# Interleaved routing chains, and the output bias moved into spare rows of a correction stack, in a two-layer adapter and expert kernel

### Which function is being tuned?

```python
# layer 0
h = x @ W0.T + bias0 + 0.5 * (x @ A0[label0]) @ B0.T          # per sequence
logits = h @ route_w.T                                         # 8 experts
weight = one_hot(argmax(logits)) * max(logits)                 # top 1
x = x + sum_e weight[e] * (h @ A[e].T) @ Bw[e].T
# layer 1
h = x @ W1 + (x @ A1[label1]) @ B1[label1]                     # per sequence
probs = softmax(h @ W_router.T)                                # top 2 of 8, then made to sum to 1
lora = 2 * sum_e combine[e] * (h @ A_stack[e].T) @ B_stack[e].T
out = x + (h @ W_base.T + b_base) + lora                       # x: the input of layer 1
```

### What was edited?

Three things change. The routing chains of VectorE for layer 1 of pair p and for layer 0 of pair q are written interleaved, each step waiting only for its own predecessor, where before each step waited for the one just issued; the second layer-1 chain is interleaved with the sums and low parts of `x1`. The bias `b_base` is no longer broadcast to 128 partitions and added by VectorE: it is loaded as one row, split into a high and a low part (ScalarE, VectorE), and two transfers put these into two spare rows of `g1_stack` for all sequences, where `u1` holds ones. The finished accumulators are then copied to `y` by ScalarE (the last half by VectorE). `turn_gated0` of pair 0 also comes two calls earlier.

```diff
+    PASS_SLOT = (1, 2, 5)
+    BIAS_SLOT = (0, 4)
...
+        b_base_n = y[0:1, 2, :]
+        b_base_s = [y[0:1, h, :].bitcast(F32R) for h in range(2)]
...
-            sp.dma_start(b_base_all[:, :], b_base.rearrange("(a n) -> a n", a=1).to_broadcast([P, D])).then_inc(b_base_in, 16)
+            sp.dma_start(b_base_n, b_base.rearrange("(a n) -> a n", a=1)).then_inc(b_base_in, 16)
...
             sp.wait_ge(zeroed, Z_G1_STACK)
+            for h, ready in enumerate((b_base_high, b_base_low)):
+                sp.wait_ge(ready, 1)
+                sp.dma_start(g1_stack[BIAS_SLOT[h]:BIAS_SLOT[h] + 1, :, SIDE:NCAT].bitcast(F32),
+                             b_base_s[h].bitcast(F32).unsqueeze(1).to_broadcast([1, B, D])
+                             ).then_inc(bias_stacked, 16)
             for k, (a, b) in enumerate(BLOCKS):
                 sp.wait_ge(*low_of(F_G1 + k))
                 for n, (_, part) in enumerate(PASSES):
-                    sp.dma_start(g1_stack[n:P:SLOTS, :, a:b].bitcast(F32), g1[part][:, a:b].bitcast(F32)
+                    sp.dma_start(g1_stack[PASS_SLOT[n]:P:SLOTS, :, a:b].bitcast(F32), g1[part][:, a:b].bitcast(F32)
                                  ).then_inc(g1_stacked[k], 16)
...
 # GpSimd
+            pool.wait_ge(zeroed, Z_U1)
+            for at in BIAS_SLOT:
+                pool.memset(u1[:, :, 0:1, at:at + 1].bitcast(F32), 1.0).then_inc(ones_set, 1)
...
 # TensorE, pair 0
                     pe.wait_ge(g1_stacked[0], 16 * len(PASSES))
+                    pe.wait_ge(bias_stacked, 16 * len(BIAS_SLOT))
                 turn_u0(q, 0)
                 turn_u0(q, 1)
                 adapt_side1(p, 0)
...
                     turn_u1(p, 1)
+                    turn_gated0(q, 0)
+                    turn_gated0(q, 1)
                     adapt_base1(p, 0)
                     base1(p, 1, early)
                     adapt_side1(p, 1)
-                    turn_gated0(q, 0)
-                    turn_gated0(q, 1)
                     ffn1(p, 0)
...
 # ScalarE
+            def copy_y(p, side):
+                t = 2 * p + side
+                if t == B - 1:
+                    act.wait_ge(y_filled, t + 1)
+                    copy(y[:, y_slot(t), 0:HB], base_part(t)[:, 0, :]).then_inc(y_ready, 1)
+                    return
+                act.wait_ge(y_filled, t + 1)
+                if p > 0:
+                    act.wait_ge(stored[side], 16 * p)
+                copy(y[:, side, :].rearrange("p (a b) -> p a b", a=2), base_part(t)).then_inc(y_ready, 1)
...
+            act.wait_ge(b_base_in, 16)
+            copy(b_base_s[HIGH], b_base_n).then_inc(b_base_high, 1)
             copy(exp_b1_s[HIGH][:, :], exp_b_n[:, 1, :], scale=SCALE_FFN1).then_inc(exp_b1_high, 1)
             high_x1(0, 0)
...
                 copy_u0t(q, 1)
+                if p > 0:
+                    copy_y(p - 1, 1)
                 exp1(p, 0)
...
                 high_gated0(q, 1)
+                copy_y(p, 0)
                 high_x1(q, 0)
...
 # VectorE
+            def route1_and_0(p, q):
+                best = best1(p, 0)
+                below1(p, 0, best)
+                at = best1_at(p, 0, best)
+                best_a = best0(q, 0)
+                firsts = first1(0, at)
+                best_b = best0(q, 1)
+                chose = choose1(0, firsts)
+                at_a = best0_at(0, best_a)
+                weighed = weigh1(p, 0, chose)
+                at_b = best0_at(1, best_b)
+                inverted = invert1(0, weighed)
+                weighed_a = weigh0(0, at_a)
+                gate_1(p, 0, inverted)
+                weighed_b = weigh0(1, at_b)
+                gate_0(0, weighed_a)
+                gate_0(1, weighed_b)
+
+            def route1_and_x1(p, q):
+                sum_x1(q, 0)
+                sum_x1(q, 1)
+                best = best1(p, 1)
+                low_x1(q, 0)
+                below1(p, 1, best)
+                at = best1_at(p, 1, best)
+                low_x1(q, 1)
+                chose = choose1(1, first1(1, at))
+                gate1(p, 1, chose)
...
             sum_m1(3, 0)
             sum_m1(3, 1)
+            dve.wait_ge(b_base_high, 1)
+            low(b_base_s[LOW], b_base_n, b_base_s[HIGH]).then_inc(b_base_low, 1)
             dve.wait_ge(exp_b1_high, 1)
...
-                    sum_y(p - 1, 1)
-                route1(p, 0)
-                if p == 0:
-                    low_u1(p, 1)
-                    route0(q, 0)
-                    route0(q, 1)
-                else:
-                    route0(q, 0)
-                    route0(q, 1)
-                    low_u1(p, 1)
+                route1_and_0(p, q)
+                low_u1(p, 1)
                 low_gated1(p, 0)
                 low_gated0(q, 0)
                 low_gated0(q, 1)
-                sum_y(p, 0)
-                sum_x1(q, 0)
-                sum_x1(q, 1)
-                low_x1(q, 0)
-                low_x1(q, 1)
-                route1(p, 1)
+                route1_and_x1(p, q)
```

More of the change, by code:

```diff
@@ L52, in adaln_ffn_kernel @@
     SLOTS = P // R1
-    U1 = len(PASSES)
+    PASS_SLOT = (1, 2, 5)
+    BIAS_SLOT = (0, 4)
     NW = NCAT + D
@@ L77, in adaln_ffn_kernel @@
         cat1_w1_n = sb("cat1_w1_n", [P, KC, NW])
-        b_base_all = sb("b_base_all", [P, D])
         labels_n = sb("labels_n", [1, 2, B], I32)
@@ L151, in adaln_ffn_kernel @@
         nought_ready = sem("nought_ready")
+        b_base_high, b_base_low, bias_stacked, ones_set, last_y_ready = (
+            sem(n) for n in ("b_base_high", "b_base_low", "bias_stacked", "ones_set", "last_y_ready"))
         labels_in, exp_b_in, b_base_in, lora1_gathered, w1_rest_in = (
@@ L270, in _ @@
                     for a, b in ((0, HB), (HB, D)) if t == B - 1 else ((0, D),):
-                        sp.wait_ge(y_ready, t + 1 + a // HB)
+                        if a == 0:
+                            sp.wait_ge(y_ready, t + 1)
+                        else:
+                            sp.wait_ge(last_y_ready, 1)
                         sp.dma_start(out[t, :, a:b], y[:, y_slot(t), a:b]).then_inc(stored[side], 16)
@@ L499, in turn_u1 @@
                 pe.wait_ge(u1_low, 2 * p + side + 1)
+                if p == 0 and side == 0:
+                    pe.wait_ge(ones_set, len(BIAS_SLOT))
                 turn(bank_x1_u1[:, side * P:(side + 1) * P],
@@ L689, in high_u1 @@
                 at = U1_AT[side]
-                copy(u1[:, side, :, 0:U1 - 1], acc_of(2 * p + side)[:, at:at + R1].unsqueeze(2).to_broadcast([P, R1, U1 - 1])
-                     ).then_inc(u1_high, 1)
+                copy(u1[:, side, :, PASS_SLOT[0]:PASS_SLOT[1] + 1],
+                     acc_of(2 * p + side)[:, at:at + R1].unsqueeze(2).to_broadcast([P, R1, 2])).then_inc(u1_high, 1)
             def copy_u1t(p, side):
@@ L784, in _ @@
             high_gated1(p, 1)
+            copy_y(p, 0)
+            copy_y(p, 1)
         @block.vector
@@ L795, in _, with marked @@
             steps = [0]
-            def finished(ins):
+            def marked(ins):
                 steps[0] += 1
                 ins.then_inc(dve_step, 1)
-                dve.wait_ge(dve_step, steps[0])
+                return steps[0]
             def low_w1(n, chunks, a, b):
@@ L819, in sum_m1, with after, scores0, best0 @@
                                   diag[:, at + a:at + b], ALU.add).then_inc(prep_low, 1)
-            def route0(q, side):
-                scores = bank_l0[side][:, ER:SIDE]
-                dve.wait_ge(l0_ready, 2 * q + side + 1)
[L824 to L828, removed]
+            def after(step):
+                dve.wait_ge(dve_step, step)
+            def scores0(side):
+                return bank_l0[side][:, ER:SIDE]
+            def best0(q, side):
+                dve.wait_ge(l0_ready, 2 * q + side + 1)
+                return marked(dve.max(top0[:, side, :], scores0(side)))
+            def best0_at(side, best):
+                after(best)
+                return marked(dve.max_index(top0_at[:, side, :], top0[:, side, :], scores0(side)))
+            def weigh0(side, at):
+                after(at)
+                return marked(dve.scalar_tensor_tensor(out=gate0[:, side, :], in0=expert_no[:, :],
+                                                       scalar=top0_at[:, side, 0:1], in1=scores0(side),
+                                                       op0=ALU.is_equal, op1=ALU.mult))
+            def gate_0(side, weighed):
+                after(weighed)
                 dve.tensor_tensor(gated0[:, side, :].rearrange("p (e r) -> p e r", e=E),
@@ L832, in route0 @@
                                   ).then_inc(gated0_ready, 1)
+            def route0(q):
+                best = [best0(q, side) for side in range(2)]
+                at = [best0_at(side, best[side]) for side in range(2)]
+                weighed = [weigh0(side, at[side]) for side in range(2)]
+                gate_0(0, weighed[0])
+                gate_0(1, weighed[1])
             def low_gated0(q, side):
```

(71 more changed lines are left out.)

### Where does the old version spend its time?

One profiled execution on the slowest core, in us unless ns is written; L12 is line 12 of the kernel. 1 busy time (PEld: TensorE's weight loads), 2 busy tenths in 40 slices (PEclk: granted clock), 3 DMA queues, 4 the chain that ended last, 5 costly groups with the idle time before them and its releaser, 6 DMA issues.

```text
span 90.8 us, 1708 instructions
## 1 busy us (share of the span) xinstructions
PE 86.7 (95%) x586; PEld 83.1 (91%) x586; DVE 55.7 (61%) x196; ACT 32.6 (36%) x94; POOL 22.7 (25%) x47
## 2 busy tenths in 40 slices
PE   5999999999999999999999999999999999999960
PEld 5978999998999999999899999999999999998850
DVE  0032899433667934058789378659638689748770
ACT  5264776917225522222151331314230305222110
POOL 7994000999750032404000200300200200000000
PEclk9999999999999999999999999999999999999999
DMA  2999999760440199600006402030003002000306
GB/s 35 368 266 359 406 395 370 210 216 29 116 157 16 27 312 215 118 8 4 0 0 200 153 35 80 0 115 0 0 0 116 6 23 92 4 0 0 115 23 208
DMA packets 7018, 10.90 MB, mean 120 GB/s; under 512 B 738, under 2 KB 4322, under 8 KB 7010
## 3 DMA queue, kind: packets, MB, share of 16 engines
q1 hardware_dynamic: 7010, 10.80, 36.9%
HBM read 7.70 MB, written 2.10 MB: 108 GB/s over the span
## 4 chain that ended last, share of the span: by engine, by line
PE 93%; DVE 2%; ACT 1%; issue 1%
PE acc L364 50%; PE layer L444 10%; PE layer L364 6%; PE bank_x_u L538 4%; PE acc L418 4%; PE bank_x_u L364 4%; PE layer L397 3%; PE layer L454 2%; PE layer L356 2%; PE bank_x_u L356 1%; PE acc L508 1%; PE bank_gated L356 1%; PE bank_x_u L405 1%; PE bank_gated L397 1%; PE acc L514 1%; DVE y L896 1%
## 5 line engine op out<-in xcount | busy, mean ns | idle before, releaser
L364 PE MATMUL acc<-m_b,x_t 128*128 128x408 f32 x84 | 17.9, 356 | 0.0
L364 PEld LDWEIGHTS acc<-m_b,x_t 128*128 128x128 f32 x84 | 15.1, 188 | 0.0
L364 PE MATMUL acc<-cat_w_s 128*128 128x392 f32 (+1 forms) x78 | 13.3, 321 | 0.0
L364 PE MATMUL acc<-m_a,x_t 128*128 128x256 f32 x84 | 12.3, 284 | 0.0
L364 PEld LDWEIGHTS acc<-cat_w_s 128*128 128x128 f32 x78 | 11.8, 188 | 0.4
L364 PEld LDWEIGHTS acc<-m_a,x_t 128*128 128x128 f32 x84 | 11.3, 190 | 0.1
L444 PE MATMUL layer<-m,x_t 128*128 128x168 f32 x64 | 10.3, 306 | 0.0
L311 POOL CAST m_b<-lora_g 128x64 fp32r<-128x64 f32 x8 | 2.7, 332 | 30.2 <-PE acc L364 30.2
L793 DVE TENSOR_TENSOR cat_w_s<-cat_w_n,cat_w_s 128x512 fp32r<-128x512 f32 (+2 forms) x9 | 5.9, 692 | 6.9 <-ACT cat_w_s L660 6.9
L444 PEld LDWEIGHTS layer<-m,x_t 128*128 128x128 f32 x64 | 9.4, 189 | 0.0
L660 ACT ACTIVATE x_t<-x_f 128x512 fp32r<-128x512 f32 x8 | 5.1, 632 | 7.8 <-DVE x_f L841 7.6
(11 more groups left out here) (104 smaller groups left out, 151.5 us busy)
## 6 DMA issues: line engine op xcount, KB each, us to landing
x_t<-in_x_turned_dram SPq DMA_DIRECT2D x4, 512.0 KB, 4.0
cat_w_n<-in_cat_w_dram SPq DMA_DIRECT2D x4, 452.0 KB, 4.9
out_dram<-y SPq DMA_DIRECT2D x7, 256.0 KB, 2.0
w_cat_n<-in_w_cat_dram SPq DMA_DIRECT2D x4, 340.5 KB, 8.2
g_stack<-g SPq DMA_DIRECT2D x3, 196.0 KB, 4.6
cat_w_n<-in_cat_w_dram SPq DMA_DIRECT2D x1, 512.0 KB, 9.1
lora_a_g<-in_lora_a_dram SPq DMA_DIRECT2D x8, 64.0 KB, 2.1
exp_b_n<-in_exp_b_dram SPq DMA_DIRECT2D x1, 512.0 KB, 7.9
```

The costliest lines, as they stand in the source:

```text
L364: last = pe.matmul(dst, left[a], right[b], start=start and n == 0, stop=stop and n == 2, skip_group_check=True)
```

### What were the times without the change?

| | before |
|---|---|
| median of 3 runs | 92.73 us (92.69 to 93.4) |
| profiled execution: time | 92.91 us |
| profiled execution: span | 90.8 us |
| TensorE (PE) busy | 86.7 us, 95% of the span |
| VectorE (DVE) busy | 55.7 us, 61% |
| ScalarE (ACT) busy | 32.6 us, 36% |
| GpSimd (POOL) busy | 22.7 us, 25% |
| TensorE's granted clock, mean | 1.0 of full speed |

### Faster or slower?

Change in run time: +3.4%.

The changed kernel takes 96.47 us as a median of four executions (95.08 to 96.95), against 92.71 us for the kernel before. The ratio is 1.0342 with a 95% interval of 1.0274 to 1.0409: it is slower by 3.4%.

What follows compares the result with a forecast made beforehand. The prediction took TensorE to bound the kernel, with 93% of the chain that ended last. It summed 92.73 us + 4.4 us of idle stretch - 0.3 us of savings = 96.8 us, between 95.2 and 98.0.

Steps and rivals of the forecast that it cites:

- The path: Start of pair 0: TensorE waits before turning u0 for VectorE's low part, two bias issues and three stack issues.
- The size of the wait: Before the turning of u0 in pair 0: a new TensorE idle stretch of 4.0 to 4.5 us.
- The clock: TensorE's granted clock behind the idle stretch in pair 0: the prediction gave it no term.
- The savings: VectorE work shortened or moved to ScalarE: 0.3 us, in TensorE's short waits and at the last output.
- No slack behind the hole: After TensorE's new idle stretch in pair 0: nothing later repays its 4.0 to 4.5 us.
- the second block of columns adds nothing: Stack block 1 in pair 0: follows 1.8 us later, is needed 3.5 us later, so adds no wait.

### Why the time came out near the forecast, and which steps did not hold

The main cause: SyncE's two bias transfers stand ahead of the six that build the correction stack, and the second of them waits for a low part that VectorE computed only behind the last sum of M1 (ready at 36.6 us). The stack therefore landed at 42.0 us, TensorE stood idle for 2.51 us, and at half clock behind it lost 1.26 us more. With that low part made one operation earlier, and everything else of the change kept, the kernel took 92.60 us and not 96.47 us (the kernel before beside it: 92.85 us); with the bias rows alone added to the kernel before, it took 5.75% longer than that kernel.

- *The path.* I said that TensorE would wait at the turning of u0 for the first block of the stack, through VectorE's last sum, the low part, two bias issues and three stack issues. The chain after has this path, but with one bias issue and not two: the transfer of the high part had been issued at 31.5 us. The third stack issue was put at 38.7 us and began at 38.66 us, and that agreement is luck: one issue of 0.64 us fell away, and the last sum ran 0.45 us later in the profiled execution (35.62 us) than in the kernel before.
- *The size of the wait.* I put the landing at 4.2 to 4.8 us, from the transfers before, and the idle stretch at 4.0 to 4.5 us, 4.4 us in the sum. (A landing at 42.9 to 43.5 us, less products that end at 39.1 us, gives 3.8 to 4.4 us.) The third transfer landed in 3.35 us, and the idle stretch was 2.51 us: this term was too large by 1.9 us. About 1.4 us of that is the landing, against the upper end that the sum took. The rest is the bias issue too many (0.6 us), less small gaps between the issues; the later start of the stage moved the low part and the end of TensorE's products alike (0.45 and 0.46 us), so it did not shorten the wait. Why the landing was shorter stays open. Before, SyncE issued a load of 512 KB at 30.57 us, just ahead of the stack transfers at 31.01 us, and the third of these took 6.1 us; after, that load was issued at 31.02 us, 6 us ahead of them, and the DMA engines' share was 0.00 from 35 to 37 us. That fits a load that held the transfers up. But with the low part made earlier the load had landed at about 33.6 us, the third transfer was issued at 34.90 us, and it still took 4.44 us.
- *The clock.* I had no term for it. In the kernel after, TensorE's granted clock was 0.50 (1.2 GHz) behind the hole and 1.00 (2.4 GHz) ahead of it. With products of zeros in the hole it stayed at 1.00: the turning of u0 still came only at 41.90 us, the stretch from there to the first score of pair 2 took 8.17 us and not 9.43 us, and the kernel took 94.89 us. The Trainium skill, "TensorE: Matmul & The Clock Gate", section "What's actually happening", says that the gate has these two states and goes by how busy TensorE has been of late; the two levels in the windows agree.
- *The savings.* I gave 0.3 us. The trace shows 0.65 us in the later pairs (from the first score of pair 2 to the last correction product) and 0.18 us behind them. The first is the interleaved chains: alone they took 0.62 us off the same stretch, and the kernel to 92.42 us against 92.85 us, as they cost 0.31 us in pair 0. The second fits the last output being copied by ScalarE and VectorE at once and not by VectorE in two pieces: with the chains alone that end took 3.98 us, with the whole change 3.74 to 3.78 us.
- *No slack behind the hole; the second block of columns adds nothing.* Both held. TensorE waited for the stack once only, and the later pairs gave back no more than the chains alone do.

So the path was right, and that the forecast of 96.8 us landed 0.3 us from the median is in part luck. Errors of opposite sign met: the idle stretch 1.9 us too large and the savings 0.5 us too small, against a clock loss of about 1.3 us that was left out and a turning of u0 that was 0.62 us later, beside the idle time, in the profiled execution.

### What carries over to other kernels?

A queue that issues in order hands the latest of its waits to everything behind it. When a new transfer with a new producer is put ahead of old ones, date the producer on its own engine's list first; here moving one operation of 0.67 us ahead of a sum that waits for TensorE was worth 3.9 us. The Trainium skill, "DMA: Bandwidth & Descriptors", section "Rules for kernel authors", advises to issue a transfer early and wait on its semaphore late. The traces agree: issued from 31.0 us, with landings of 4.2 to 6.1 us, the stack never held TensorE up; issued from 37.3 us, with landings of 3.0 to 3.4 us, it did.

Size an idle stretch of TensorE with a second term for its clock, and take a landing time as a range and not as a median: the third transfer of the stack took 6.1 us before the change, 3.35 us after it and 4.44 us with the low part made earlier. Count on a queue only the issues that really stand behind the late wait.

### What did the runs show of the hardware that I had not expected?

Behind an idle stretch of 2.51 us the granted clock of TensorE stood at 0.50 in three full one-microsecond windows, with the engine busy throughout; behind one of 2.89 us, in another kernel, it stayed at 1.00. Executions of one kernel differ in it: the whole change took 95.08 us in an execution with a mean clock of 0.996, and 96.43 and 96.50 us in two with 0.981 and 0.982. The mean alone does not tell what it costs: with the low part made earlier, one execution had a mean of 0.952 and took 92.70 us, like the others of that kernel. What decides whether the clock falls remains open.

A TensorE whose products the profile shows as busy for 39.77 of 39.79 us still had 0.6 us to give when VectorE's dependent chains were interleaved. The rows of its weight loads are the ones that show it: they waited four times for VectorE in that stretch, 0.70 us in all.
